# A two-layer recurrent network: the preparation of the split weights is shared out anew

**Profile.** How to read it: one execution, slowest core, us unless ns; L and a number is a source line. 1 busy time by engine, 2 the same in 40 slices (tenths; PEclk the granted TensorE clock), 3 DMA queues, 4 the chain that set the end, 5 groups by cost and what they waited for, 6 DMA issues and landing times.

```text
span 1699.9 us, 70861 instructions
## 1 busy us (share of the span) xinstructions
PE 1653.5 (97%) x32336; PEld 1623.6 (96%) x32336; DVE 1395.3 (82%) x2952; ACT 868.6 (51%) x2116; POOL 18.8 (1%) x42
## 2 busy tenths in 40 slices
PE   4899999999999999999999999999999999999996
PEld 3789999999999999999999999999999999999996
DVE  7888888888888888888888888888888888888877
ACT  4554545555545545545545555555545545544543
POOL 0000000000000000000000000000000000000000
PEclk9999999999999999999999999999999999999999
DMA  7102100000000000000000000000000000000000
GB/s 255 59 14 76 40 15 27 28 28 15 28 15 27 28 28 15 27 15 27 28 28 15 27 16 27 28 27 15 26 17 27 28 27 15 17 26 27 15 15 27
DMA packets 17261, 52.92 MB, mean 31 GB/s; under 512 B 1472, under 2 KB 1600, under 8 KB 16960
## 3 DMA queue, kind: packets, MB, share of 16 engines
q1 hardware_dynamic: 16816, 48.25, 7.8%
q10 hardware_dynamic: 144, 0.13, 0.0%
HBM read 31.60 MB, written 16.78 MB: 28 GB/s over the span
## 4 chain that ended last, share of the span: by engine, by line
PE 91%; DVE 5%; ACT 1%; issue 1%; DMA 0%; POOL 0%; DVEq 0%; POOLq 0%
PE ps_proj L1109 13%; PE ps_proj L1086 12%; PE ps_ig L1097 10%; PE ps_fo L1097 9%; PE ps_ig L1109 9%; PE ps_diff L1109 9%; PE ps_fo L1098 5%; PE ps_ig L1098 5%; PE ps_rnn L1097 5%; PE ps_fo L1101 3%; PE ps_ig L1101 3%; PE ps_rnn L1098 2%; PE ps_fo L1100 2%; PE ps_ig L1100 2%; PE ps_rnn L1101 2%
## 5 line engine op out<-in xcount | busy, mean ns | idle before, releaser
L1097 PE MATMUL ps_ig<-h_parts,wh_hi 128*128 128x128 f16 x3072 | 356.0, 220 | 6.4 <-DVE wh_lo L705 3.9
L1097 PE MATMUL ps_fo<-h_parts,wh_hi 128*128 128x128 f16 x3072 | 354.5, 220 | 0.0
L1098 PE MATMUL ps_ig<-h_parts,wh_lo 128*128 128x64 f16 x3072 | 352.4, 193 | 0.0
L1098 PE MATMUL ps_fo<-h_parts,wh_lo 128*128 128x64 f16 x3072 | 351.1, 193 | 0.0
L1097 PEld LDWEIGHTS ps_ig<-h_parts,wh_hi 128*128 128x128 f16 x3072 | 288.4, 98 | 8.0 <-issue 5.7
L1097 PEld LDWEIGHTS ps_fo<-h_parts,wh_hi 128*128 128x128 f16 x3072 | 287.5, 98 | 0.1
L1098 PEld LDWEIGHTS ps_ig<-h_parts,wh_lo 128*128 128x128 f16 x3072 | 274.4, 98 | 0.0
L1098 PEld LDWEIGHTS ps_fo<-h_parts,wh_lo 128*128 128x128 f16 x3072 | 273.6, 98 | 0.0
L579 ACT ACTIVATE z_ig<-z_ig 128x256 f32<-128x256 f32 x128 | 53.3, 417 | 414.5 <-DVE z_ig L834 414.5
L1101 PE MATMUL ps_ig<-h_parts,wh_hi 128*128 128x128 f16 x1024 | 225.7, 220 | 0.0
L1101 PE MATMUL ps_fo<-h_parts,wh_hi 128*128 128x128 f16 x1024 | 225.3, 220 | 0.0
(11 more groups left out here) (164 smaller groups left out, 5433.4 us busy)
## 6 DMA issues: line engine op xcount, KB each, us to landing
xT<-in_x SPq DMA_DIRECT2D x32, 512.0 KB, 3.5
out<-arena SPq DMA_DIRECT2D x32, 512.0 KB, 2.7
arena<-in_Wx SPq DMA_DIRECT2D x5, 1024.0 KB, 8.5
arena<-in_Wh SPq DMA_DIRECT2D x5, 1024.0 KB, 13.8
spare<-in_Wx SPq DMA_DIRECT2D x8, 512.0 KB, 5.2
spare<-in_h ACTq DMA_DIRECT2D x1, 128.0 KB, 4.1
bias<-in_biases SPq DMA_DIRECT2D x1, 10.0 KB, 11.7
```

Of the source, the lines that this page charges most:

```text
L1097: nc.tensor.matmul(whole, hi, both, start=(k == 0), stop=False)
L1098: nc.tensor.matmul(first, lo, upper, start=False, stop=False)
```

**Old kernel.**

| | before |
|---|---|
| median of 3 runs | 1702.47 us (1702.12 to 1702.67) |
| profiled execution, its time and span | 1701.8 us, 1699.9 us |
| TensorE busy | 1653.5 us (97%) |
| VectorE busy | 1395.3 us (82%) |
| ScalarE busy | 868.6 us (51%) |
| GpSimd busy | 18.8 us (1%) |
| chain that ended last, by engine | PE 91%, DVE 5%, ACT 1%, issue 1% |
| TensorE busy in 0 to 25 us, 25 to 45, 45 to 60, 60 to 80, 80 to 100 | 0.00, 19.89, 11.06, 18.17, 18.63 us |

**Task.**

```python
def lstm(x, h0, Wx, Wh, b):                  # Wx, Wh: 512 x 2048
    xz = einsum('ntd,dk->ntk', x, Wx) + b
    def step(carry, xz_t):
        h, c = carry
        i, f, o, g = split(xz_t + h @ Wh, 4, axis=1)
        c = sigmoid(f) * c + sigmoid(i) * tanh(g)
        h = sigmoid(o) * tanh(c)
        return (h, c), h
    ...                                      # scan over the 128 steps
def rnn(x, h0, Wx, Wh, b):                   # Wx, Wh: 512 x 512
    ...                                      # h = tanh(x_t @ Wx + b + h @ Wh)
x = x + lstm(x, cond, L0_Wx, L0_Wh, L0_b)
out = x + rnn(x, cond, L1_Wx, L1_Wh, L1_b)
```

**Change tried.**

- **Maxima.** ScalarE takes over piece 1 and half of piece 3 of `wx0`, and pieces 1 and 3 of `wh0`: it writes magnitudes and accumulates their row sums, which stand as upper bounds in place of maxima.
- **Upper parts.** Piece 0 of `wx0` is made in two halves of 256 columns. GpSimd makes the upper parts of pieces 1 and 3 of `wh0`.
- **Products.** A chunk's eight matmuls with upper weights come first and its four with lower weights last, and TensorE waits for the lower part only there.
- **Order.** In the prologue ScalarE's and VectorE's work is put into another order. In block 0 all four pieces of the second layer's weights stand at the end of a step, where two of them stood between the gates.

```diff
--- before.py
+++ after.py
@@ -200,7 +200,7 @@
         NAMES = ("h0", "wx0", "wh0_ig", "wh0_fo", "wx1", "wh1")
         HALVES = NAMES[2:4]
 
-        MAXIMA = {n: 1 if n == "h0" else 2 if n in HALVES else C for n in NAMES}
+        MAXIMA = {n: 1 if n == "h0" else 2 if n in HALVES else C + 1 if n == "wx0" else C for n in NAMES}
         part_max = {n: sb(f"part_max_{n}", [P, MAXIMA[n]]) for n in NAMES}
         all_max = {n: sb(f"all_max_{n}", [P, MAXIMA[n]]) for n in NAMES}
         all_max_whole = sb("all_max_whole", [P, 1])
@@ -225,7 +225,7 @@
                                     for half in range(2)]
 
 
-        PIECES_TO = {"wx0": G, "wh0": 2 * G, "wx1": 2 * G + C, "wh1": 2 * G + 2 * C}
+        PIECES_TO = {"wx0": G + 1, "wx1": G + 1 + C, "wh1": G + 1 + 2 * C}
         LOADS = {"wx0": G, "wh0": G, "wx1": 1, "wh1": 1}
         w_loaded = {n: [sem(f"w_loaded_{n}{i}") for i in range(LOADS[n])]
                     for n in LOADS}
@@ -237,12 +237,15 @@
         bias_subtracted = sem("bias_subtracted")
         out_stored = [sem(f"out_stored{i}") for i in range(YB)]
         w_part_maxed = sem("w_part_maxed")
+        wx0_summed, wh0_summed = sem("wx0_summed"), sem("wh0_summed")
         w_all_maxed = sem("w_all_maxed")
         scale_steps = sem("scale_steps")
         block_steps = sem("block_steps")
         w_scaled = sem("w_scaled")
         w_hi_ready = sem("w_hi_ready")
         w_lo_ready = sem("w_lo_ready")
+        wh0_hi_ready, wh0_lo_ready = sem("wh0_hi_ready"), sem("wh0_lo_ready")
+        wh0_hi_by_pool = sem("wh0_hi_by_pool")
         h0_hi_ready, h0_lo_ready = sem("h0_hi_ready"), sem("h0_lo_ready")
         cell_zeroed = sem("cell_zeroed")
         x_maxed = sem("x_maxed")
@@ -399,16 +402,27 @@
                                                ABSMAX).then_inc(x_all_maxed, 1)
 
             def max_over_partitions(name):
+                if name == "wx0":
+                    pool.wait_ge(wx0_summed, 2)
+                if name in HALVES:
+                    pool.wait_ge(wh0_summed, HALVES.index(name) + 1)
                 pool.wait_ge(w_part_maxed, NAMES.index(name) + 1)
                 nc.gpsimd.partition_all_reduce(all_max[name][:, :], part_max[name][:, :], P,
                                                ABSMAX).then_inc(w_all_maxed, 1)
 
+            def hi_of_wh0(n):
+                pool.wait_ge(w_scaled, NAMES.index(scale_name("wh0", n)) + 1)
+                nc.gpsimd.tensor_scalar(piece("wh0", wh0[0], n), piece("wh0", stage_wh0, n), scale[scale_name("wh0", n)],
+                                        None, ALU.mult).then_inc(wh0_hi_by_pool, 1)
+
             max_over_partitions("h0")
             max_of_x(0)
             max_over_partitions("wx0")
+            max_over_partitions("wh0_ig")
+            hi_of_wh0(1)
+            max_over_partitions("wh0_fo")
+            hi_of_wh0(3)
             max_of_x(1)
-            max_over_partitions("wh0_ig")
-            max_over_partitions("wh0_fo")
 
             def blocks(k):
                 if k.first:
@@ -427,7 +441,19 @@
             def hi_of_weights(name, n):
                 act.wait_ge(w_scaled, NAMES.index(scale_name(name, n)) + 1)
                 nc.scalar.activation(piece(name, PARTS[name][0], n), piece(name, STAGE[name], n),
-                                     ACT.Copy, scale=scale[scale_name(name, n)]).then_inc(w_hi_ready, 1)
+                                     ACT.Copy, scale=scale[scale_name(name, n)]
+                                     ).then_inc(wh0_hi_ready if name == "wh0" else w_hi_ready, 1)
+
+            def sum_of_wh0(n):
+                act.wait_ge(w_loaded["wh0"][n], 16)
+                nc.scalar.activation(piece("wh0", wh0[1], n), piece("wh0", stage_wh0, n), ACT.Abs,
+                                     accum_out=part_max[scale_name("wh0", n)][:, 1:2]).then_inc(wh0_summed, 1)
+
+            def hi_of_wx0_half(half):
+                act.wait_ge(w_scaled, NAMES.index("wx0") + 1)
+                columns = slice(half * 2 * P, (half + 1) * 2 * P)
+                nc.scalar.activation(piece("wx0", wx0[0], 0)[:, :, columns], piece("wx0", stage_wx0, 0)[:, :, columns],
+                                     ACT.Copy, scale=scale["wx0"]).then_inc(w_hi_ready, 1)
 
             def read_lstm_chunk(k, m):
 
@@ -541,7 +567,14 @@
             last.then_inc(h0_hi_ready, 1)
             hi_of_second_rows(0)
             hi_of_first_rows(0)
-            hi_of_weights("wx0", 0)
+            act.wait_ge(w_loaded["wx0"][1], 16)
+            nc.scalar.activation(piece("wx0", wx0[1], 1), piece("wx0", stage_wx0, 1), ACT.Abs,
+                                 accum_out=part_max["wx0"][:, 1:2]).then_inc(wx0_summed, 1)
+            act.wait_ge(w_loaded["wx0"][G - 1], 16)
+            nc.scalar.activation(piece("wx0", wx0[1], G - 1)[:, KH:C, :], piece("wx0", stage_wx0, G - 1)[:, KH:C, :],
+                                 ACT.Abs, accum_out=part_max["wx0"][:, C:C + 1]).then_inc(wx0_summed, 1)
+            hi_of_wx0_half(0)
+            hi_of_wx0_half(1)
             hi_of_weights("wx0", 1)
             act.wait_ge(bias_loaded, 16)
 
@@ -630,18 +663,21 @@
                     if s > 0 and k.last:
                         read_last_products(s - 1)
 
-                    if k.prologue and s == 1:
+                    if k.prologue and s == 0:
+                        sum_of_wh0(1)
                         read_chunks(2)
                         hi_of_weights("wx0", 2)
+                    if k.prologue and s == 1:
+                        sum_of_wh0(3)
+                        read_chunks(2)
                         hi_of_weights("wx0", 3)
+                    if k.prologue and s == 2:
+                        hi_of_weights("wh0", 0)
+                        read_chunks(2)
+                        hi_of_weights("wh0", 2)
                     if k.prologue and s == 3:
-                        hi_of_weights("wh0", 0)
-                        read_chunks(1)
-                        hi_of_weights("wh0", 1)
                         read_chunks(len(chunks))
-                        hi_of_weights("wh0", 2)
                         hi_of_second_rows(1)
-                        hi_of_weights("wh0", 3)
                         hi_of_first_rows(1)
                     if k.first and s in (1, 2):
 
@@ -679,18 +715,21 @@
             def max_of_piece(name, n):
 
                 dve.wait_ge(w_loaded[name][n if LOADS[name] == G else 0], 16)
+                rows = piece(name, STAGE[name], n)
+                if name == "wx0" and n == G - 1:
+                    rows = rows[:, 0:KH, :]
                 part = scale_name(name, n)
-                column = n % MAXIMA[part]
-                last = nc.vector.tensor_reduce(part_max[part][:, column:column + 1], piece(name, STAGE[name], n),
+                column = 0 if part in HALVES else n
+                last = nc.vector.tensor_reduce(part_max[part][:, column:column + 1], rows,
                                                AX_XY if LOADS[name] == G else AX_X, ALU.max,
                                                apply_absolute_value=True)
-                if column == MAXIMA[part] - 1:
+                if part in HALVES or n == C - 1:
                     last.then_inc(w_part_maxed, 1)
 
             def scale_of_weights(name):
                 dve.wait_ge(w_all_maxed, NAMES.index(name) + 1)
                 maxima = [all_max[name][:, i:i + 1] for i in range(MAXIMA[name])]
-                if MAXIMA[name] == C:
+                if MAXIMA[name] >= C:
 
                     scale_step(nc.vector.tensor_reduce(all_max_whole[:, :], all_max[name][:, :], AX_X, ALU.max))
                     maxima = [all_max_whole[:, :]]
@@ -700,10 +739,19 @@
                 nc.vector.reciprocal(scale[name], inv[name]).then_inc(w_scaled, 1)
 
             def lo_of_weights(name, n):
-                dve.wait_ge(w_hi_ready, PIECES_TO[name] - C + n + 1)
+                if name == "wh0":
+                    dve.wait_ge(wh0_hi_by_pool if n % 2 else wh0_hi_ready, n // 2 + 1)
+                else:
+                    dve.wait_ge(w_hi_ready, PIECES_TO[name] - C + n + 1)
                 a, h, l = (piece(name, v, n) for v in (STAGE[name], PARTS[name][0], PARTS[name][1]))
-                nc.vector.scalar_tensor_tensor(l, a, scale[scale_name(name, n)], h, ALU.mult,
-                                               ALU.subtract).then_inc(w_lo_ready, 1)
+                nc.vector.scalar_tensor_tensor(l, a, scale[scale_name(name, n)], h, ALU.mult, ALU.subtract
+                                               ).then_inc(wh0_lo_ready if name == "wh0" else w_lo_ready, 1)
+
+            def lo_of_wx0_half(half):
+                dve.wait_ge(w_hi_ready, half + 1)
+                columns = slice(half * 2 * P, (half + 1) * 2 * P)
+                a, h, l = (piece("wx0", v, 0)[:, :, columns] for v in (stage_wx0, *wx0))
+                nc.vector.scalar_tensor_tensor(l, a, scale["wx0"], h, ALU.mult, ALU.subtract).then_inc(w_lo_ready, 1)
 
```

(55 more changed lines are left out.)

**Effect.** New time over old: 1.0081, so slower.

The changed kernel takes 1716.25 us (median of 6 runs, 1715.9 to 1717.05) against 1702.39 us before: a ratio of 1.0081, 95% interval 1.007 to 1.0092, or 13.9 us more. The forecast was 1701.0 us.

The account below looks back on a forecast made before the run. Weight preparation bounds the kernel where the change acts; TensorE is full from about 120 us. Start-up gains 5.8 us, block 0 costs 4.9, partly absorbed by TensorE: net gain 1.5 us, 1701.0 us, range 1696.5 to 1705.5.

Parts of the forecast that it names:

- The step that failed: Start-up, GpSimd's upper parts of wh0: no profile row; up to about 5 us each they would delay nothing.
- The prediction's other side: Start-up: GpSimd's upper parts take 10 us each, hold gates f and o; gain only 2 us, time 1705.5 us; no separate chance.
- The start-up gain: Start-up: TensorE starts at 20 us in place of 25.11; first gate sum at 51.5 us, 5.8 us sooner.
- A wait of about 3 us: Start-up, fifth chunk: waits about 3 us, as ScalarE runs two row sums and an upper part before emptying the first bank.
- The cost in block 0: Block 0, second layer's pieces behind the step no longer hidden: four steps of 1.1 to 1.3 us, about 4.9 us.
- Two of three terms: First gate sum 5.8 us sooner in the start-up, and about 4.9 us lost over block 0's four steps.

**Why the prediction was wrong.**

- **The main cause.** GpSimd had only reduced over partitions during the start-up; the change gave it two multiplications between its reductions. At each change of kind 5.8 to 7.2 us passed, 26.0 us in four stretches (22.8 us without the time in which an operand was missing too), beside 11.2 us of multiplication, in a line on which the scale of gates f and o, the second multiplication and the scale of the next input block wait. With these upper parts on ScalarE and all else as changed the kernel took 1697.96 us in place of 1716.25: 18.3 us, more than the whole loss of 13.9 us. With the same multiplications made next to each other, behind the reduction for f and o, it took 1708.03 us: 8.2 us less with two changes of kind fewer and nothing between the two multiplications. How the 18.3 us divide between the changes of kind, the multiplications and the order was not measured.
- **The step that failed.** The prediction said that GpSimd's upper parts "have no row" and that up to about 5 us each they would delay nothing, so it put them at nothing. The multiplications took 5.44 and 5.75 us, a little over that bound. What was missing was the price of going to them and back, and the place: the reduction for f and o stood behind the first of them, so its result came at 45.97 us, not near 32.2 us as without multiplications. The prediction's other side, in which these upper parts hold the gates f and o, had the right direction, but with 10 us a multiplication it reached only 1705.5 us; with the way in and back the two took 37 us.
- **The Trainium skill bears on this.** Its page "GPSIMD Engine Reference", section "Instruction dispatch", says that the first call into a freshly loaded GpSimd kernel pays about 6 us of code loading that no instruction in the profile shows. The traces agree with the size (5.76 to 7.24 us, put down to "issue") and have no instruction that covers the time, only a `MODIFY_POOL_CONFIG` of under 0.1 us at its start. They add that such a stretch stands at every change between the two kinds, in both directions; that it is code loading here is the page's reading, the traces show the time alone. By that figure the four changes would be 24 us, an estimate; the rows have 26.0.
- **How it reached the end.** Through VectorE's order. On the chain of work that ended last stand 4.23 us of the first change of kind, 5.44 us of the first multiplication and 5.58 us of the change back; then, behind the scale of f and o, 5.29 us in which a VectorE instruction on 128x2 elements stood until the second multiplication ended, and 4.08 us of the last change, behind which the scale of the next input block is made. In VectorE's order all this comes ahead of the first gate sum, which came at 68.15 us in place of 57.31 before the change. TensorE's longest wait is a side effect: ScalarE stood 11.03 us at an upper part without its scale, the emptying of PSUM banks stood behind it in its order, and TensorE waited 10.46 us for a bank. With the multiplications made next to each other no wait for a bank was over 2.3 us, and the first gate sum still came at 59.52 us, against 50.42 us without multiplications on GpSimd.
- **The start-up gain without GpSimd's part was about right.** TensorE was put at 20 us and started at 19.98. The first gate sum was put at 51.5 us; with the upper parts on ScalarE and no multiplication on GpSimd it came at 50.42. A wait of about 3 us had been expected at the fifth chunk, because of row sums ahead of the emptying of banks; it measured 1.52 us.
- **The cost in block 0 was right in kind, a little too large.** Moving two of four pieces from between the gates to the end of a step was put at 4.9 us over four steps. The steps were longer by 1.22, 1.17, 0.87 and 0.62 us, together 3.88, and putting the pieces back gave 3.9 us in the changed kernel (1712.35 us) and 3.0 us where GpSimd no longer multiplied (1694.96 against 1697.96, medians; the fastest runs of the two are 3.6 us apart). TensorE was to absorb some 0.6 us of it; in the changed kernel nothing of that shows, since the 3.9 us are the whole lag.
- **The sum.** From 1702.8 us: 7.9 us less for the rest of the change, 3.0 us more for the pieces behind the step, 18.3 us more for GpSimd's multiplications make 1716.2 us. These are differences between kernels that were measured one step apart, so that they add up is no proof. Two of three terms were in the prediction, at 5.8 us less and 4.9 us more; the third was taken for nothing.

**What to carry to other kernels.**

Before an idle engine is given a second kind of work, ask what it costs to change kinds and what stands behind that work in its order; idle time of 99% is no price list. If it must be done, put work of one kind together, let the results that others wait for go first, and let a change of kind fall into a wait. Take work out of the gaps in which an engine waits for another only if its new place is a gap too.

**What the hardware showed unexpectedly.**

- In the changed kernel's start-up a reduction over partitions on GpSimd takes 0.35 to 0.42 us in five places and 2.32 us in the one where a long VectorE instruction with two tensors as input runs beside it: it starts at 24.75 us and ends at 27.07, just after VectorE's lower part of 24.47 to 26.81 us.
- The other way, VectorE's instruction on 128x2 elements took 0.22 us before the change, and 5.37 us beside a GpSimd multiplication, until that one's end at 58.87 us. With the multiplications made next to each other none ran beside it and it took 0.22 us again; there a VectorE lower part started together with the second multiplication and took 5.82 us, in place of 2.34 us elsewhere:

```profile
53.51 5.37 DVE L1067 TENSOR_SCALAR unscale_first<-inv_all 128x2 f32<-128x2 f32 x1
```

```profile
44.45 5.82 DVE L747 SCALAR_TENSOR_TENSOR wh_lo<-arena,scale_all,wh_hi 128x2048 f16<-128x2048 f32 x1 [6.99 <-POOL wh_hi L415]
```

The Trainium skill's "GPSIMD Engine Reference", section "Specifications", says that the two engines share their interfaces to SBUF, and names VectorE's instructions with two SBUF inputs or in a two-port mode as those that contend. The slow reduction and the slow lower part agree with it, since in both cases VectorE's instruction had two tensors as input; which mode the 128x2 instruction ran in no run here shows.
